# Output projection, norms and routing in one unrolled stage, and expert rows gathered through an inverse table

## The edit

`attention_output` and `route` become one function, `finish`, without hardware loops and without a barrier in between. Residual and bias of the norm (H + X + ln_b) are formed by GpSimd in `attention_inputs`. The bias bo is added by a TensorE product with a row of ones. Norm statistics are read out of PSUM. ScalarE computes x and H + x by scale and bias. Logits of all 18 tiles stay in one PSUM bank, and the routing (top two, ranks, slots) runs once over all tiles. x is stored in token order. For the slot table, VectorE builds two one-hot matrices (block and place in the block) for each of the two choices, TensorE multiplies them, and the product gives for each of 48 x 120 slots the token that fills it. `experts` gathers its rows by that table with indirect DMAs of GpSimd, 6 for each expert, issued between the 6 scatters of the expert two before. The low half of w1 moves from GpSimd to VectorE. The zero-filling of the slot table and of the trash rows is gone.

```diff
# selective_scan
-            sp.dma_start(k.out[NP:OUT_ROWS, :].rearrange("(t r) d -> r t d", r=CR), k.zeros[:, :, 0:D]).then_inc(k.zero_filled, 16)
-            for e in range(E):
-                sp.dma_start(k.slots_dram[CAPP * e:CAPP * e + CAPP, :].rearrange("(t r) d -> r t d", r=CR),
-                             k.zeros[:]).then_inc(k.zero_filled, 16)
# attention_inputs, gpsimd
-                nc.gpsimd.tensor_copy(k.X[:, ds(TC * i, TC), :], xs[:]).then_inc(kept, 1)
+                x = k.X[:, ds(TC * i, TC), :]
+                nc.gpsimd.tensor_tensor(x, xs[:], k.H[:, ds(TC * i, TC), :], ALU.add).then_inc(kept, 1)
+                pool.wait_ge(kept, i + 2)
+                nc.gpsimd.tensor_tensor(x, x, k.row("ln_b").rearrange("p (t d) -> p t d", t=1).to_broadcast([P, TC, D]),
+                                        ALU.add)
-def attention_output(k, ps, fT):
-def route(k, ps):
+def finish(k, ps, fT):
+        # sync
+            for u in range(NCH):
+                tiles = slice(TC * u, TC * u + TC)
+                sp.wait_ge(xs_ready, TC * u + TC)
+                sp.dma_start(x_rows[:, tiles, 0:D], xs[:, u % RS]).then_inc(x_stored[u % RS], 16)
+                sp.wait_ge(h_out, TC * u + TC)
+                sp.dma_start(out[:, tiles, :], k.H[:, tiles, :]).then_inc(stored, 16)
+            sp.wait_ge(meta_ready, 4)
+            sp.dma_start(x_rows[:, :, D:RW], meta[:]).then_inc(stored, 16)
+        # tensor
+            def project(u):
...
+                for j in range(TC):
+                    t = TC * u + j
+                    for q in range(DM):
+                        nc.tensor.matmul(y_bank(u, j), fT[:, q, t * P:t * P + P], W["Wo"][:, q, :],
+                                         start=(q == 0 and j != 1), stop=False, skip_group_check=True)
+                    nc.tensor.matmul(y_bank(u, j), one_row[:], k.row("bo")[0:1, :], start=False, stop=True,
+                                     skip_group_check=True).then_inc(proj, 1)
+            def logits(u):     # 6 transposes of x, then 6 products with the router's weights
...
+            project(0)
+            project(1)
+            for u in range(NCH):
+                if u + 2 < NCH:
+                    project(u + 2)
+                logits(u)
...
+            for j in range(2):
+                pe.wait_ge(table_ready, 3 * j + 3)
+                for t in range(NT):
+                    last = nc.tensor.matmul(ps[0:CR, 4, 0:2 * BLOCKS], in_place[:, j, t, :],
+                                            tagged[:, j, t].rearrange("p a b -> p (a b)"),
+                                            start=(j == 0 and t == 0), stop=(j == 1 and t == NT - 1))
+        # vector
+            def projected(u):  # bn_stats of y in PSUM, bn_aggr, var + eps, then y:
...
+                    nc.vector.scalar_tensor_tensor(y[:, u % 2, j, :], y_bank(u, j), mv[:, u, j, 0:1], k.row("ln_w"),
+                                                   ALU.subtract, ALU.mult).then_inc(y_ready, 1)
+            def normed(u):     # H, then bn_stats and bn_aggr of H
...
+                    s_h(nc.vector.scalar_tensor_tensor(k.H[:, TC * u + j, :], y[:, u % 2, j, :], rs[:, u, j:j + 1],
+                                                       k.X[:, TC * u + j, :], ALU.mult, ALU.add))
...
+            projected(0)
+            projected(1)
+            for u in range(NCH):
+                normed(u)
+                if u + 2 < NCH:
+                    projected(u + 2)
+                parameters(u)
...            # top two, ranks: as before, but over [P, NT, E] at once
+            for j in range(2):
+                s(nc.vector.tensor_tensor(in_block[:, j], along_tiles(iota_blocks, BLOCKS),
+                                          within_tile(block_of[:, j, :], BLOCKS), ALU.is_equal))
+                nc.vector.tensor_tensor(in_place[:, j], along_tiles(iota_place, CR), within_tile(place[:, j, :], CR),
+                                        ALU.is_equal).then_inc(table_ready, 1)
+                s.wait()
+                nc.vector.tensor_scalar(tagged[:, j, :, 0, :], in_block[:, j], partition, None,
+                                        ALU.mult).then_inc(table_ready, 1)
+                nc.vector.tensor_tensor(tagged[:, j, :, 1, :], in_block[:, j], within_tile(tile_no, BLOCKS),
+                                        ALU.mult).then_inc(table_ready, 1)
# experts, sync: load_rows (one DMA for each expert) is gone
# experts, vector, among the 6 results of an expert
+                    if new and t == 1:
+                        dve.wait_ge(w1_high, e + 1)
+                        nc.vector.tensor_tensor(w1l[:], w1[:], w1h[:].bitcast(F32), ALU.subtract).then_inc(w1_low, 1)
# experts, gpsimd
+            def gather(index, n, t):
+                nc.gpsimd.indirect_dma_start(rows[:, n, t, :], None, k.rows_dram,
+                                             bass.IndirectOffsetOnAxis(ap=index, axis=0)).then_inc(r_in[n], 16)
+            for e in range(2):
+                for t in range(CT):
+                    gather(k.pick[:, CT * e + t:CT * e + t + 1], e, t)
...
-                if new:
-                    pool.wait_ge(w1_high, e + 1)
-                    nc.gpsimd.tensor_tensor(w1l[:], w1[:], w1h[:].bitcast(F32), ALU.subtract).then_inc(w1_low, 1)
                 pool.wait_ge(out_free, e + 1)
                 for t in range(CT):
+                    if more(old):
+                        gather(source[:, old[1], t:t + 1], old[1], t)
                     pool.wait_ge(out_ready, CT * e + t + 1 + 2)
                     nc.gpsimd.indirect_dma_start(
```

More of the change, by code:

```diff
@@ L51 @@
 CAPP = CT * CR
-SLOTS = E * CAPP
-TRASH = SLOTS
+BLOCKS = E * CT
 META = 4
+RS = 3
+ROUTE_CONSTS = 2 * E + BLOCKS + CR + 1 + NT + 1 + BLOCKS
 RW = D + META
@@ L1422, in attention_output @@
-        staged, hx1, hx_ready, proj, y_ready, steps, hsteps, var, rstd, done = (k.sem("s8_" + n) for n in names)
-        block = c.enter_context(nc.Block())
+        sb = lambda name, shape, dt=F32: k.sb(c, "s8_" + name, shape, dt)
+        y = sb("y", [P, 2, TC, D])
+        st, hst = sb("stats", [P, 2, TC, 6]), sb("h_stats", [P, 2, TC, 6])
+        mv, hmv = sb("meanvar", [P, NCH, TC, 2]), sb("h_meanvar", [P, NCH, TC, 2])
+        ve, hve = sb("var_eps", [P, NCH, TC]), sb("h_var_eps", [P, NCH, TC])
@@ new lines, in finish @@
+        rs, hrs = sb("rstd", [P, NCH, TC]), sb("h_rstd", [P, NCH, TC])
+        shift, grow = sb("minus_mean_rstd", [P, NCH, TC]), sb("one_plus_rstd", [P, NCH, TC])
+        xs = sb("x", [P, RS, TC, D])
+        xT = sb("xT", [P, DM, CW])
+        rest, found = sb("logits_rest", [P, NT, E]), sb("found", [P, NT, E])
+        top, which = sb("top2", [P, 2, NT]), sb("top2_index_less_8", [P, 2, NT])
+        oh, junk = sb("one_hot", [P, 2, NT, E]), sb("junk", [P, 2, NT, E])
+        ex, den, diff, p0 = (sb(n, [P, NT]) for n in ("exp", "den", "diff", "first_weight"))
@@ new lines, in finish @@
+        bothb = sb("both", [P, NT, E], BF16)
+        triub, onesb = sb("triu_bf16", [P, P], BF16), sb("ones_bf16", [P, P], BF16)
+        one_row = sb("one_row", [1, P])
+        meta = sb("meta", [P, NT, META])
+        rank, keep, part, block_of, place = (sb(n, [P, 2, NT]) for n in ("rank", "keep", "part", "block", "place"))
+        in_block = sb("in_block", [P, 2, NT, BLOCKS], BF16)
+        tagged = sb("tagged", [P, 2, NT, 2, BLOCKS], BF16)
+        in_place = sb("in_place", [P, 2, NT, CR], BF16)
@@ new lines, in finish, with const @@
+        token, spare, trash = (sb(n, [CR, BLOCKS]) for n in ("token", "spare", "trash"))
+        null = sb("null_row", [1, RW])
+        consts = sb("consts", [P, ROUTE_CONSTS])
+        at = [0]
+        def const(n):
+            at[0] += n
+            return consts[:, at[0] - n:at[0]]
+        iota, iota8, iota_blocks, iota_place = const(E), const(E), const(BLOCKS), const(CR)
+        partition, tile_no, valid, trash_row = const(1), const(NT), const(1), const(BLOCKS)[0:CR]
+        names = ("consts", "init", "proj", "y", "steps", "hsteps", "var", "rstd", "var2", "rstd2", "params", "xs",
+                 "h_out", "turned", "xT", "logits", "dsteps", "diff", "exp", "both", "rank", "meta", "table",
+                 "table_out", "picked", "null", "w1_in", "w1_high")
@@ new lines, in finish, with y_bank @@
+        (consts_in, init, proj, y_ready, steps, hsteps, var, rstd, var2, rstd2, params, xs_ready, h_out, turned,
+         xT_ready, logits_ready, dsteps, diff_ready, exp_ready, both_ready, rank_ready, meta_ready, table_ready,
+         table_out, picked, null_ready, w1_in, w1_high) = (k.sem("s8_" + n) for n in names)
+        x_stored = [k.sem(f"s8_x_stored{n}") for n in range(RS)]
+        stored = k.sem("s8_stored")
+        block = c.enter_context(nc.Block())
+        def y_bank(u, j):
+            return k.tile_out(ps[:, 2 * (u % 2):2 * (u % 2) + 2], j)
@@ new lines, in over_experts, with over_tiles, along_tiles, within_tile @@
+        def over_experts(x):
```

(218 more changed lines are left out.)

351 lines of the change are left out of this document (53 added, 298 removed).

## The computation

```python
# end of the attention block (x is the normalised input of the block)
f = 0.5 * tau + 0.5 * sigma
y = f @ Wo.T + bo
h = h + x + layernorm(y) * ln_w + ln_b
# mixture of experts on x = layernorm(h), 8 experts, 2 for each token
logits = xf @ router_w.T
probs = jax.nn.softmax(logits, axis=-1)
k_probs, k_idx = jax.lax.top_k(probs, K)
k_probs = k_probs / jnp.sum(k_probs, axis=-1, keepdims=True)
flat_e = k_idx.reshape(-1)
onehot = jax.nn.one_hot(flat_e, E, dtype=jnp.int32)
rank = jnp.take_along_axis(jnp.cumsum(onehot, axis=0) - 1, flat_e[:, None], axis=1)[:, 0]
keep = rank < capacity                     # capacity 706
buf = jnp.zeros((E, capacity, H), x.dtype).at[flat_e, slot].add(dispatched)
h_e = jax.nn.silu(jnp.einsum('ech,ehf->ecf', buf, w1))
out_buf = jnp.einsum('ecf,efh->ech', h_e, w2)
combined = jnp.sum(pair_out.reshape(N, K, H) * k_probs[..., None], axis=1)
h = h + combined + x
```

## Baseline

| what | value |
|---|---|
| time, median of 3 runs | 1259.75 us (1259.34 to 1262.33) |
| profiled execution, its own time | 1261.86 us |
| span of its profile | 1260.1 us |
| granted TensorE clock, mean | 0.89 |
| TensorE matmuls busy | 994.3 us (79%) |
| VectorE busy | 734.0 us (58%) |
| ScalarE busy | 558.2 us (44%) |
| GpSimd busy | 518.7 us (41%) |

### One profiled run, no edit

One profiled execution on the slowest core, in us unless ns is written; L12 is line 12 of the kernel. 1 busy time (PEld: TensorE's weight loads), 2 busy tenths in 40 slices (PEclk: granted clock), 3 DMA queues, 4 the chain that ended last, 5 costly groups with the idle time before them and its releaser, 6 DMA issues. The chain is left out here.

```text
span 1260.1 us, 18247 instructions
## 1 busy us (share of the span) xinstructions
PE 994.3 (79%) x5374; PEld 780.0 (62%) x5374; DVE 734.0 (58%) x1779; ACT 558.2 (44%) x862; POOL 518.7 (41%) x416
## 2 busy tenths in 40 slices
PE   6959958983576794999999999621416999999996
PEld 2537746662344563777777777521415999999996
DVE  1556874655798333777777777486854334444431
ACT  1337972213676233566666665100104443555441
POOL 7020005431000115456556563352562766666673
PEclk9959988996898796999999999865557999999998
DMA  9306000000000018333543550002235344445422
GB/s 325 132 5 210 0 0 1 0 1 0 1 0 0 26 37 122 47 62 51 75 71 51 65 75 1 1 0 81 98 118 139 44 96 110 105 103 113 91 24 24
DMA packets 58059, 78.84 MB, mean 63 GB/s; under 512 B 9080, under 2 KB 50529, under 8 KB 55585
## 3 DMA queue, kind: packets, MB, share of 16 engines
q1 hardware_dynamic: 48482, 65.28, 22.4%
q0 software_dynamic: 9536, 13.07, 6.0%
HBM read 56.18 MB, written 22.14 MB: 62 GB/s over the span
## 5 line engine op out<-in xcount | busy, mean ns | idle before, releaser
L1254 PE MATMUL ps<-s_exp_and_cauchy,s_value_blocks 128*128 128x282 f32 x576 | 161.8, 419 | 3.3 <-issue 3.3
L1222 POOL TENSOR_TENSOR s_value_blocks<-s_values,s_head_sum 128x1024 f32<-128x1024 f32 x32 | 75.6, 2364 | 132.5 <-PE ps L1286 127.5
L1899 ACT ACTIVATE s_hidden<-ps 128x360 f32<-128x360 f32 x128 | 60.5, 473 | 138.6 <-PE ps L1760 137.0
L1254 PEld LDWEIGHTS ps<-s_exp_and_cauchy,s_value_blocks 128*128 128x128 f32 x576 | 104.3, 193 | 26.6 <-issue 3.9
L1797 POOL TENSOR_TENSOR s_hidden_low<-s_hidden,s_hidden_high 128x360 fp32r<-128x360 f32 x64 | 83.0, 1300 | 80.2 <-ACT s_hidden_high L1900 79.6
L1760 PE MATMUL ps<-s_w_high,s_hidden_low 128*120 128x256 f32 x384 | 107.7, 280 | 0.0
L1760 PE MATMUL ps<-s_w_low,s_hidden_high 128*120 128x256 f32 x384 | 107.5, 280 | 0.0
L1760 PE MATMUL ps<-s_w_high,s_hidden_high 128*120 128x256 f32 x384 | 107.4, 280 | 0.0
L1760 PE MATMUL ps<-s_xT_high,expert_w_high 128*128 128x360 f32 x256 | 90.4, 353 | 11.4 <-ACT s_hidden_high L1900 10.1
L1242 PE MATMUL ps<-qT,s_key_blocks 128*128 (+1 forms) x576 | 83.1, 301 | 9.8 <-POOL s_key_blocks L1213 9.8
L1242 PEld LDWEIGHTS ps<-qT,s_key_blocks 128*128 128x128 f32 x576 | 76.3, 201 | 21.7 <-issue 21.7
(11 more groups left out here) (291 smaller groups left out, 2417.5 us busy)
## 6 DMA issues: line engine op xcount, KB each, us to landing
s_values<-values SPq DMA_DIRECT2D x128, 128.0 KB, 4.0
expert_w<-in_w_dram SPq DMA_DIRECT2D x16, 1024.0 KB, 7.6
expert_rows<-empty_rows SPq DMA_DIRECT2D x8, 731.2 KB, 10.3
s_rows<-expert_rows SPq DMA_DIRECT2D x8, 731.2 KB, 6.1
patches<-in_patches_dram SPq DMA_DIRECT2D x2, 1536.0 KB, 13.2
values<-s_v SPq DMA_DIRECT2D x6, 384.0 KB, 2.5
out_dram<-H SPq DMA_DIRECT2D x6, 384.0 KB, 2.7
s_values<-values SPq DMA_DIRECT2D x128, 16.0 KB, 4.0
```

The costliest lines, as they stand in the source:

```text
L1222: nc.gpsimd.tensor_tensor(vb[:, n, 0:NKC - 1, :], v8[:, slot, 0:NKC - 1, cols], same_head, ALU.mult).then_inc(vb_ready, 1)
L1254: nc.tensor.matmul(o_pw, vb[:, n, j, :], pw[:, n, j, :], start=(j == 0), stop=(j == NKC - 1), skip_group_check=True)
L1899: nc.scalar.activation(hid[:, r % RING, :], ps[:, 2 + r % 2, 0:HC], ACT.Silu)
```

## Timing with the edit

About level: a run takes 0.26% more time than it did.

The changed kernel takes 1264.2 us (median of 7 runs, 1261.79 to 1265.34) against 1259.83 us for the kernel before on the same chip (7 runs, 1259.34 to 1262.33). The ratio is 1.0026, 95% interval [1.0016, 1.0035]: a little slower, where 1217 us was forecast. The spans of the two profiles (1262.4 and 1260.1 us) differ by less, because the profiled execution of the kernel before, at 1261.86 us, was 2.0 us above its median.

A forecast was written before the change was run, and what follows sets the result against it. A serial VectorE chain, scatters, barriers and reload fill the 160 us in front; TensorE bounds the 301 us behind. Terms 65, 8, 27, 3, 10 and 5 make 118 us, 42 less: 1260 becomes about 1217 us, range 1202 to 1234.

The forecast's parts named there:

- 65 + 8: Merged norms of both stages: 65 us with the filling of the pipeline, and 8 us of tail after the last chunk.
- 3 + 10 + 5: Before the experts: barrier 3 us, gathers of which 6 must land first 10 us, turning and splitting first rows 5 us.
- The change shortens only those 160 us: Attention's last write to experts' steady matmuls: only these 160 us shrink, to 118; the TensorE-bound 301 us behind stay.
- The check of GpSimd's budget: Experts: a tile costs GpSimd about 3.2 us against about 3.5 us of TensorE, so no loss expected.
- The strongest way to the other side: Experts: GpSimd falls behind, each of 6 experts waits 7.6 us for its gathers, 46 us in all: 1264 us; slower 0.04.
- 65 us, between both limits: Norms: 65 us, between the limits of VectorE (6.7 us per chunk) and TensorE at half clock (10 to 12 us).
- The half clock: Norms: TensorE runs at the half clock, about 10 to 12 us per chunk, a projection of 12 matmul records 4.88 us.
- Routing: After the norms: routing once over all tiles with the table takes 27 us, two one-hot passes of 5 us dominating.
- The first gathers: Before the experts: 12 gathers at 1.0 us plus gaps, of which 6 must land first, 10 us.
- Zero-filling off the path, the added sums hidden: Attention and before: zero-filling off the path, extra adds of the attention's inputs hidden under TensorE; no separate size given.

## Review

### Why the prediction was wrong

The forecast was 42 us less; the kernel became 4.4 us slower (1264.2 against 1259.8 us). The main cause of the measured outcome: 14.4 us were gained in front of the experts, and GpSimd's gathers in the experts' loop took them back. With those gathers replaced by plain DMAs of as many bytes from fixed rows, and nothing else, the kernel took 1246.9 us, 17.3 us less, and the experts 303.3 us instead of 318.1. That the front gained only 14.4 us has two causes of its own. VectorE computed scale and shift of a chunk only behind the statistics of the projection two chunks on (15.4 us less when that order alone was changed). And the bias product of one row kept TensorE at the half clock (23.5 us less when it alone was spread over 128 rows). With the gathers taken out, the bias product left out and the order changed, the kernel took 1202.8 us.

Two steps of the prediction failed. It put the norms at 73 us, and they took 104.7: 31.7 us of the miss. It let the experts keep their 301 us, and they took 318.1: 17 us. The routing, the barrier and the first gathers together gave back 4 us.

Term by term, in us, from the attention's last write on:

| part | forecast | changed kernel | three edits together |
|---|---|---|---|
| norms of 6 chunks, to the last logits | 65 + 8 | 104.7 | 59.9 |
| routing and slot table | 27 | 20.6 | 20.6 |
| barrier, first gathers, first turned rows | 3 + 10 + 5 | 20.2 | 18.8 |
| experts to the end | 301 | 318.1 | 303.1 |

- **"The change shortens only those 160 us" and the 301 us behind them stay.** This step failed: no loss was expected in the experts, and they took 17 us more. The check of GpSimd's budget went by about 3.5 us of TensorE per tile; the tile takes 2.83 us. GpSimd's side was right: 3.24 us for a gather, a scatter and two gaps, forecast 3.2. So it loses 0.4 us on each of 6 tiles, and some 2 us more in the gather that runs beside VectorE's low half of w1 (3.02 us long instead of 1.02). Together that is 4.5 us of arrears per expert; GpSimd starts on the next expert's hidden values that much later, ScalarE waits for it, and the period is 38.7 instead of 36.2 us, 6 times. That makes 15 us; with the gathers replaced by plain DMAs the experts took 14.8 us less, and the 2 us that were left beyond the 301.3 of before stay open. How the 4.5 us divide between the gathers' own time and VectorE's work beside them was not run. No row was given for the 3.5 us; the distance between two results in the trace before (2.83 us, VectorE's copies at 1163.28 and 1166.11) was there to read.
- **The strongest way to the other side** (gathers and scatters do not fit beside a tile's matmuls, each expert waits for its 6 gathers, 1264 us; slower had a chance of 0.04) was this mechanism, named but given too little weight. Its price was too high, though: an expert takes 2.5 us longer, not 7.6. Most of a gather does fit beside a tile, so that arrears of 4.5 us are left; that the ring of hidden values takes up the other 2 us is argued from the waits, not shown. That its total, 1264 us, equals the measured one is chance: it added 46 us in the experts to a gain of 42 us in front, and the runs showed 17 and 14.
- **"65 us, between both limits": VectorE 6.7 us, TensorE 10 to 12 us per chunk.** The mis-sized term, and the largest part of the miss. TensorE had 13.7 us in a chunk (9.5 for projection and bias, 1.5 for transposes, 2.7 for logits), 82 us for 6 chunks. Part of this is a row read wrongly: the projection of 4.88 us was taken for one at the half clock, but the granted clock was 0.50 only in its first 4 us (831.79 to 835.79) and 0.94 in the microsecond behind. Wholly at 0.50 the same 12 records take 6.0 us (9.45 less 3 x 1.15 for the bias). Beside that the engines did not overlap as supposed: VectorE computed scale and shift of a chunk only after the statistics of the projection two chunks on, so TensorE's idle time and its work were added, to 18.7 us. With that one order changed the period was 14.5 us, and the norms took 91.2 us. A limit per engine is reached only if the order of waits lets the engines run at the same time.
- **The half clock** was assumed for TensorE, and it came so; but it was taken as given, and it need not have been. In the kernel before, the granted clock was 0.62 from 801.5 to 806 us, during the first projection, and 1.00 from 806 to 821 (2.85 us for 12 records at 807 us, 4.54 at 801). In the changed kernel TensorE was busier and stayed at 0.50 from 805 us to the end of the stage. With the bias product over 128 rows instead of one the clock was 1.00 from 805 to 815 us, and the kernel 23.5 us faster.
- **Routing** was right in kind and smaller than forecast (20.6 for 27 us): the one-hot tables took 4.6 us for each of two passes, forecast 5, and the rest less.
- **The first gathers** took 13.3 us (from the first issue at 925.8 to the first turning of rows at 939.1), not 10. One of the first six was 2.28 us long, beside the first low half of w1 on VectorE, which is 1.3 us of the difference; the sixth issue ended at 934.65, and its rows were turned 4.5 us later. The Trainium skill, "SBUF — State Buffer", section "SBUF: two separate sides", says that VectorE and GpSimd share a port pair as an exclusive lock: a VectorE operation with two inputs in SBUF, once started, blocks a GpSimd operation that reads SBUF until it ends. The trace agrees: 3.02 us for a gather, which reads its row numbers from SBUF, beside an fp32 subtraction of two SBUF tensors of 2.28 us on VectorE, 1.02 us for the others.
- **Zero-filling off the path, the added sums hidden** was right: the attention ends at 798.90 us, 799.05 before, in profiles that spread by 3 us there.

Not tried: gathers kept on GpSimd but issued in its idle time between the hidden halves; gathers with the low half of w1 back on GpSimd; and the 128-row bias together with the changed order, two edits that leave nothing of the computation out.

### What to carry to other kernels

An engine with slack in the mean can be short in one phase: weigh its added work against the distance between two results in that phase, read from the trace, and look for the point at which its arrears reach the next phase. In an unrolled pipeline, write down which engine waits for which chunk before adding up limits; a small operation put behind a large one of a later chunk can close a ring. Where a stage with many small products shows the half clock although TensorE is busy, look for products of a single row among them; a bias by 128 equal rows of 1/128 costs no more instructions.

### What the runs showed of the hardware that was not expected

In the stretch from 805 to 810 us TensorE was busy for 5.00 of 5.00 us at a granted clock of 0.50 (1.2 GHz) while each two products of a projection were followed by a product of one row, and for 5.00 of 5.00 us at 1.00 (2.4 GHz) when the same product ran over 128 rows. The Trainium skill, "TensorE: Matmul & The Clock Gate", Part 1, says that the gate goes by how busy TensorE has been and that activity releases it. By the busy time in the profile this trace does not agree; the measurement decides here.

An indirect DMA on GpSimd of 120 rows took 1.02 us of the engine for a gather and 1.62 us for a scatter with addition, with 0.30 us between two; a subtraction of 2.28 us on VectorE stretched the gather beside it to 3.02 us and, where only scatters were left, the scatter beside it to 2.81 us.
